# Router columns joined to the first expert matmul, gates from pairwise comparison, and one weight load cut in two

## The chip, the cores and the metric

The kernel runs on all 8 cores of one Trainium2 chip. The 64 images are shared out, 8 to a core; weights are repeated on each core and the cores do not talk to one another. The metric is the device time in microseconds of the slowest core. Instructions are issued in order on each engine (TensorE, VectorE, ScalarE, GpSimd, and SyncE for DMAs), and engines wait for one another with semaphores. In the profile they are PE, DVE, ACT, POOL and SP.

## What is computed

One layer of a vision tower on 196 patches an image (batch 64, width 192, 12 heads of 16). Cut to what matters:

```python
tokens = patches @ W_map + b_map            # 196 x 768 -> 192, class row in front, positions added
x = layernorm over the whole image(tokens) * ln_w + ln_b
h = tokens + soft_attention(x)              # q, k, v from one 16x16 matrix a head
h = concat(cls_tok, h)                      # 198 rows
h = h + fixed_point_attention(layernorm(h)) # 16-bit rounding at every step, no softmax
x = layernorm(h)
probs = softmax(x @ router_w.T + router_b)  # 8 experts
top_probs, ids = top_k(probs, 2)
w = top_probs / (sum(top_probs) + 1e-9)
h = h + sum over the two of w * (x @ expert_w[id].T + expert_b[id])
```

All eight experts are computed for every row, and the gate, zero for six of them, multiplies each.

## The kernel before

Each of the 8 images passes the stages load, embed, soft (soft attention, three groups of four heads, six pairs) and fixed attention (qkv, fixed). An image has 198 rows, worked on as two tiles of 99. For the experts the 8 x 198 = 1584 rows are moved by DMA (`move.rows`, line 905) into units of two tiles of 128 rows: six whole units 0 to 5, and unit 6 with one tile of 48 rows. So there are 13 expert tiles.

A step is named stage.step, with the image or unit behind it. `step_table` (L66 on) lists each step with its engine or engines, a nominal duration and what it must wait for. `Plan` (L253 on) turns the table into one fixed order for each engine before the kernel is built: a list scheduler that always takes the ready step of the smallest rank within a window of 100 ns, where the rank comes from the image, the length of work behind the step, and constants by stage and by step (`BACK`, `EXTRA`). It also gives out the matmul banks of PSUM: 4 banks of kind G and 2 double banks of kind S. A bank is filled by a PE step and is free again when the step named in the table has emptied it. PE steps come in three tilings of the array ("rows", "columns", "whole", `tiling_of`); the plan counts 95 ns for a change. Where the plan leaves PE idle for long it puts in filler matmuls on a tile of ones (L1201).

The work around the change, for a unit u:

- `route.bn` to `route.x3` on DVE and POOL normalise the rows, `route.pxT` turns them on PE (L953), `route.xT` copies them to `xTR`, `route.high` and `route.low` split them into two parts `xTC_high` and `xTC_low`.
- `route.prt` (`router`, L1178 and L1179) multiplies `xTR` by the router's weights `Wr`: two plain float32 matmuls of 8 columns for each tile, each recorded twice in the trace, into a G bank.
- `route.logits` (L1578) adds the bias `br`, `route.top` (L1584) finds the largest, `route.sc` (L1589) subtracts it, `route.exp` (L1320) is the exponential on ACT.
- `route.gate0` to `route.gate19` (L1600 to L1642) are 20 DVE instructions in a chain: sum, reciprocal and product of the softmax, then twice maximum, equality and a rank to break ties, then the quotient.
- `experts.pe0` to `experts.pe7` (`expert_pair`, `five_products` L1003 to L1007): for tile t = u % 2 and expert pair q = u // 2, five matmuls of 384 columns (two experts) in a G bank, weights `We_high` and `We_low`, bias in the last.
- `experts.acc0` to `experts.acc7` (L1661): two DVE instructions each, product with the gate added to `acc`. The first two wait for `route.gate19` of the unit, and only `acc` empties the bank of its `pe`.

So the gates and the expert matmuls of a unit run side by side, both behind `route.xT`. At the end of the kernel only this work is left.

At the start SP issues loads in this order: map weights and image 0, `ident`, the addends (pos, base, ln_w, ln_b), soft attention's weights `Wa_raw` (97 rows of 2304 bytes, `hiA<-w_a_dram` in the profile), image 1, then the weights of fixed attention. `setup.pwa` (L1062, L1063) on PE waits for `Wa_raw` and stands in PE's order ahead of `embed.psq` of image 0.

Of the kernel before, what the change touches and what calls it, by code (L numbers as in the profile page):

```python
# [17 lines left out]
W = 192  # L18
# [24 lines left out]
GATE_STEPS = 20  # L43
# [35 lines left out]
def step_table(images):  # L79
# [110 lines left out]
    either("route.xT", {"ACT": 610, "DVE": 700}, "route.pxT route.high-1 route.low-1 route.prt-1")  # L190
# [56 lines left out]
ODD_TILE = [f"experts.{step}{u}" for step in ("pe", "acc") for u in range(1, NE, 2)]  # L247
# [5 lines left out]
class Plan:  # L253
# [5 lines left out]
    SWITCH, LEAN = 95.0, {"DVE": 276.81}  # L259
    STAGGER, WINDOW = 19915.92, 100.0  # L260

    BACK = {"move": -97844.86, "setup": 168978.38, "load": 115247.1, "embed": -22746.77, "soft": -62191.24, "qkv": 11639.75,
            "fixed": -51938.63, "route": -941.72, "experts": 80075.29}

    EXTRA = {"load.x": 6972.36, "load.high": 23702.79, "load.low": 44505.98, "embed.ptok": 37.3, "embed.tok": 4371.62, "embed.psum": 11762.25,
             "embed.negmean": -13347.57, "embed.sq": 2468.73, "embed.psq": 3625.37, "embed.var": 9696.95, "embed.rstd": -3678.66, "embed.xc": -11922.21,
             "embed.xw": 14468.41, "embed.xn": 15628.15, "embed.pxT": -896.71, "embed.xT": 9488.28, "embed.pv": -5400.2, "embed.v": 5028.92,
             "soft.pqk": 7305.85, "soft.hi": -19308.04, "soft.q": 1543.72, "soft.k": -27570.8, "soft.pmx": -672.98, "soft.mx": 9481.9,
             "soft.n": 3787.83, "soft.pnm": -4403.63, "soft.nma": -22526.05, "soft.nmb": 10052.13, "soft.psc": -2611.33, "soft.p": -1385.88,
             "soft.pz": -1645.47, "soft.z": 2418.88, "soft.pzt": 5202.13, "soft.rden": -5788.1, "soft.hm": -1014.46, "soft.H": 14122.62,  # L270
             "qkv.bn": 6960.26, "qkv.mv": 2274.45, "qkv.var": 12894.82, "qkv.rstd": -24453.87, "qkv.scale": -7287.4, "qkv.x2a": 5130.5,
             "qkv.x": -21834.83, "qkv.pxT": 11498.35, "qkv.xT": 36017.53, "qkv.high": 6536.7, "qkv.low": -1520.85, "qkv.pqk": 8617.35,
             "qkv.qk": -1168.0, "qkv.pv": 11211.76, "qkv.v": -8310.21, "qkv.hq": -9412.18, "qkv.hk": -26267.65, "qkv.mid": -16926.64,
             "qkv.vB": -3696.71, "fixed.pst": -4243.19, "fixed.st": -357.22, "fixed.psc": -39.42, "fixed.s": -11434.29, "fixed.f": -12444.87,
# [148 lines left out]
def tower(nc, x, pos, base, ln_w, ln_b, wmap, w_a, w_b, b_b, w_p, b_p, w_r, b_r, w_e, b_e, cls, eye, out):  # L423
    images = x.shape[0]
    ctx = ExitStack()
    with ctx:
# [937 lines left out]
        def _(dve):  # L1364
# [207 lines left out]
            def logits_kept(u):  # L1572
                dve.wait_ge(*done("route.prt", u))
                if u:

                    dve.wait_ge(*done("route.exp", u - 1))
# [268 lines left out]
```

## Time and profile before

| | us |
|---|---|
| three runs, median (lowest to highest) | 357.09 (356.5 to 359.68) |
| the profiled execution's own time | 362.08 |
| span of its slowest core, core 2 | 360.3 |
| spans of all cores | 350.2 to 360.3 |

| engine, core 2 | busy us | share of the span |
|---|---|---|
| PE | 329.2 | 91% |
| DVE | 289.1 | 80% |
| ACT | 215.5 | 60% |
| POOL | 80.2 | 22% |

The span goes from the first to the last instruction; 1.8 us of the execution's time lie around it. Busy PE time is the union of overlapping matmuls with modelled ends, and includes the fillers. PEclk, or the clock, is the mean granted TensorE clock as a share of full speed: the two levels are 1.2 and 2.4 GHz, so 0.50 is the lower one throughout a stretch and 1.00 the upper.

### The profile page before, as it was taken

What the parts mean: (1) busy time and instruction counts of PE and PEld (TensorE: products, weight loads), DVE (VectorE), ACT (ScalarE), POOL (GpSimd) and SP (SyncE); (2) the same over time, 40 slices, a digit from 0 to 9 for tenths busy, and PEclk for the clock granted to TensorE, in tenths of its full rate; (3) what the DMA queues carried; (4) which work ended last, traced back from release to release, by engine and by line L of the source; (5) the groups of instructions that cost most, each with busy time, mean ns of one, the idle gap of its engine ahead of it and who ended that gap; (6) DMA issues with size and microseconds to landing.
All of it is one profiled execution on the core that took longest, in us unless ns stands there. A gap on an engine that the chain in (4) does not pass through costs nothing.

```text
span 360.3 us, 9030 instructions; the slowest of 8 cores (350.2 to 360.3 us)
## 1 busy us (share of the span) xinstructions
PE 329.2 (91%) x3144; PEld 267.0 (74%) x3144; DVE 289.1 (80%) x854; ACT 215.5 (60%) x393; POOL 80.2 (22%) x120
## 2 busy tenths in 40 slices
PE   8559888898999999989989999999999989997995
PEld 8548676586787677777767787777677779796985
DVE  6223998869688897699998898798885899888686
ACT  4117667646596879687599565589994843901100
POOL 7520453216205322143020014002100310000000
PEclk9955898596799999999999997699999999998699
DMA  6837320002002000000000000000000001000000
GB/s 173 223 89 211 99 71 23 2 2 67 2 3 70 0 11 10 13 8 2 19 2 2 20 3 0 1 2 2 25 16 15 8 11 32 22 12 30 17 8 26
DMA packets 8159, 12.14 MB, mean 34 GB/s; under 512 B 1043, under 2 KB 5231, under 8 KB 7987
## 3 DMA queue, kind: packets, MB, share of 16 engines
q1 hardware_dynamic: 8115, 11.57, 11.5%
q8 instruction: 26, 0.43, 0.5%
q14 instruction: 18, 0.15, 0.1%
HBM read 9.13 MB, written 1.22 MB: 29 GB/s over the span
## 4 chain that ended last, share of the span: by engine, by line
PE 42%; DVE 12%; issue 5%; ACT 3%; DMA 2%; SPq 1%; POOL 0%; DVEq 0%; ACTq 0%
PE G L1131 7%; PE G L953 6%; PE G L1160 4%; PE G L1003 3%; DVE acc L1661 3%; PE S L1120 3%; PE S L1027 2%; PE G L1007 2%; DMA rows<-H 2%; PE G L1005 2%; PE G L1006 2%; PE G L1004 2%; PE S L1086 1%; PE S L1109 1%; SPq L905 1%
## 5 line engine op out<-in xcount | busy, mean ns | idle before, releaser
L1440 DVE TENSOR_REDUCE nm<-S 99x4 f32<-99x788 f32 x48 | 45.8, 970 | 6.7 <-PE S L1086 6.4
L1272 ACT ACTIVATE PA<-S 99x792 f32<-99x792 f32 x48 | 38.8, 833 | 6.7 <-PE S L1109 6.3
L1661 DVE SCALAR_TENSOR_TENSOR acc<-G,gate,acc 128x192 f32<-128x192 f32 x91 | 37.7, 415 | 5.4 <-PE G L1007 3.0
L1227 ACT ACTIVATE S<-S 99x800 int16<-99x800 f32 x48 | 40.0, 835 | 3.5 <-PE S L1120 3.2
L1427 DVE SCALAR_TENSOR_TENSOR stA<-hiA,Wa,S 128x396 fp32r<-128x396 f32 x48 | 29.6, 621 | 4.4 <-ACT hiA L1227 3.8
L1027 PE MATMUL S<-xTA,Wa 64*128 64x198 f32 x192 | 27.3, 418 | 1.5 <-DVE nm L1440 1.2
L1227 ACT ACTIVATE hiA<-S 128x792 fp32r<-128x792 f32 x24 | 19.9, 830 | 11.9 <-PE S L1027 11.9
L965 PE MATMUL G<-W_map_high,XT_high 128*99 128x192 f32 x96 | 26.7, 278 | 0.2 <-issue 0.2
L1131 PE MATMUL G<-PA,vA 99*32 99x198 f32 x384 | 24.8, 375 | 1.8 <-ACT PA L1272 1.7
L966 PE MATMUL G<-W_map_low,XT_high 128*99 128x192 f32 x96 | 25.6, 267 | 0.0
L967 PE MATMUL G<-W_map_high,XT_low 128*99 128x192 f32 x96 | 25.5, 266 | 0.0
L1027 PEld LDWEIGHTS S<-xTA,Wa 64*128 64x128 f32 x192 | 19.9, 232 | 5.1 <-issue 4.2
L1131 PE MATMUL G<-SB,vB 99*32 99x200 f32 x384 | 21.6, 338 | 1.0 <-ACT z L1227 0.4
L1003 PE MATMUL G<-We_high,xTC_high 128*128 128x384 f32 x52 | 21.9, 422 | 0.6 <-DVE acc L1661 0.4
L637 ACT ACTIVATE stA<-G 2x396 fp32r<-2x396 f32 x36 | 17.6, 491 | 7.9 <-PE G L953 6.6
L1086 PE MATMUL S<-stA 64*99 64x198 f32 x192 | 19.3, 294 | 2.9 <-DVE stA L1427 1.7
L1109 PE MATMUL S<-stA 64*99 64x198 f32 x192 | 20.1, 300 | 1.7 <-DVE nm L1440 1.3
L1120 PE MATMUL S<-stB 64*99 64x200 bf16 x192 | 18.2, 265 | 1.3 <-DVE stA L1427 0.9
L1086 PEld LDWEIGHTS S<-stA 64*99 64x99 f32 x192 | 12.8, 174 | 8.2 <-issue 3.7
L640 POOL TENSOR_TENSOR XT_low<-XT,XT_high 128x588 fp32r<-128x588 f32 x9 | 12.9, 1431 | 26.3 <-DVE XT_high L637 13.7
L1109 PEld LDWEIGHTS S<-stA 64*99 64x99 f32 x192 | 13.0, 172 | 7.6 <-issue 4.0
L637 ACT ACTIVATE SB<-S 99x800 f32<-99x800 int16 x21 | 18.3, 873 | 0.3
(200 smaller groups left out, 892.5 us busy)
## 6 DMA issues: line engine op xcount, KB each, us to landing
XT<-x_dram SPq DMA_DIRECT2D x16, 294.0 KB, 3.3
SB<-w_e_dram SPq DMA_DIRECT2D x1, 1536.0 KB
out_dram<-acc SPq DMA_DIRECT2D x6, 192.0 KB, 2.0
PA<-wmap_dram SPq DMA_DIRECT2D x2, 288.0 KB, 4.6
PA<-w_b_dram SPq DMA_DIRECT2D x1, 576.0 KB
rows<-H SPq DMA_DIRECT2D x4, 74.2 KB
Wp<-w_p_dram SPq DMA_DIRECT2D x1, 288.0 KB
hiA<-w_a_dram SPq DMA_DIRECT2D x1, 218.2 KB
```

The costliest lines, as they stand in the source:

```text
L637: return nc.scalar.activation(dst, src, ACT.Copy) if self.key == "ACT" else nc.vector.tensor_copy(dst, src)
L1003: mm(dst, x_high[:, 0, rows], w_high[:, 0, columns], start=True, stop=False)
L1027: last = mm(b[:, pair, s * ROWS:(s + 1) * ROWS], Wqk[rows, g, s, :], xTA[rows, g, :], start=True, stop=True)
L1086: last = mm(s[0:T, h, t * ROWS:(t + 1) * ROWS], stA[rows, g, 0, pair, tile_rows(t)], stA[rows, g, 1, pair, :], start=True, stop=True)
L1109: last = mm(s[0:T, h, t * ROWS:(t + 1) * ROWS], stA[rows, g, 1, pair, tile_rows(t)], stA[rows, g, 0, pair, :], start=True, stop=True)
L1120: last = mm(s[0:T, h, t * 2 * TP:(t + 1) * 2 * TP], st[:, 1, t * TP:t * TP + T], st[:, 0, :], start=True, stop=True)
L1131: last = mm(b[32 * j:32 * j + 32, 0:n], v[:, t, 4 * g + j, :], weights[0:T, pair, j % 2, t, :], start=(t == 0), stop=(t == 1))
L1227: return nc.scalar.activation(dst, src, ACT.Copy, scale=scale)
L1272: nc.scalar.activation(PA[0:T, (PAIRS * i + p) % D_PARTS].rearrange("p h c r -> p h (c r)"), bank(f"soft.psc{p}", i)[0:T, :, 0:2 * ROWS], ...
L1427: v.scalar_tensor_tensor(stA[:, g, s], hiA[:, (GROUPS * i + g) % D_HIGH, :, columns], low_rows[:, s:s + 1], bank(f"soft.pqk{g}", i)[:, :, ...
L1440: v.tensor_reduce(nm[:, (GROUPS * i + g) % 2, pair], scores[:, :, :, 1:], AX.X, ALU.max, negate=True)\
L1661: v.scalar_tensor_tensor(acc[:, d, t, :], bank(f"experts.pe{u}", i)[:, e * W:(e + 1) * W], gate[:, i % D_XTC, t, 2 * q + e:2 * q + e + 1], ...
```

## The change

Three things are done, and the plan's constants are changed with them.

1. **Router.** `Wr`, `route.prt` and `route.logits` go. The router's 8 columns stand in front of the experts' in `We_high` and `We_low` (1544 columns for 1536), and the first expert matmuls of each tile (`pe0`, `pe1`) have 392 columns for 384. The bias is in the same bias rows. `experts.logit0` and `experts.logit1` copy 8 columns of PSUM to `logits`, on ACT or DVE.
2. **Gates.** The 20 chained steps become: `top`, `shift`, `exp` (ACT); `same` and `above` compare each of the 8 logits with each other one (64 results a row and tile, bfloat16); `first` (POOL or DVE) keeps equals of smaller index, `ahead` (POOL or DVE) adds, `count` sums how many stand ahead of each; `kept` keeps the exponentials of the two with fewer than 1.5 ahead; `all`, `both`, `den`, `rec`, `gate`. These belong to the stage experts, and start from `pe0` and `pe1` of the unit.
3. **Loads.** `Wa_raw` is loaded by two DMAs, 96 rows and 1 row. The loads of `Wr` and of `br` twice (with image 2) go; behind image 3 there are six DMAs for three, behind a wait for GpSimd's first constants.
4. **The plan.** A new constant `STAY` = 1913.47 lowers the rank of a PE step that has the tiling of the step before it; `BACK`, `EXTRA`, `STAGGER` and `LEAN` have other values.

```diff
-    add("route.prt", "PE", 910, "route.xT", "G", "route.logits")
-    add("route.logits", "DVE", 190, "route.prt route.exp-1")
-    add("route.top", "DVE", 190, "route.logits")
-    add("route.sc", "DVE", 190, "route.top")
-    add("route.exp", "ACT", 220, f"route.sc route.gate{GATE_STEPS - 1}-1")
-    for k in range(GATE_STEPS):
-        add(f"route.gate{k}", "DVE", 185, (f"route.gate{k - 1}" if k else "route.exp")
-            + (f" experts.acc{NE - 1}-{D_XTC} experts.acc{NE - 2}-{D_XTC}" if k == GATE_STEPS - 1 else ""))
...
         add(f"experts.acc{u}", "DVE", 850, f"experts.pe{u} " + (
-            f"experts.acc{u - 2}" if u >= 2 else f"route.gate{GATE_STEPS - 1} experts.out-{D_ACC}"))
+            f"experts.acc{u - 2}" if u >= 2 else f"experts.gate experts.out-{D_ACC}"))
+    for t in (0, 1):
+        either(f"experts.logit{t}", {"ACT": 220, "DVE": 170}, f"experts.pe{t} experts.gate-1")
+    add("experts.top", "DVE", 190, "experts.logit0 experts.logit1")
+    add("experts.shift", "DVE", 190, "experts.top")
+    add("experts.exp", "ACT", 220, "experts.shift")
+    add("experts.same", "DVE", 240, "experts.logit0 experts.logit1")
+    either("experts.first", {"POOL": 350, "DVE": 240}, "experts.same")
+    add("experts.above", "DVE", 240, "experts.logit0 experts.logit1 experts.count-1")
+    either("experts.ahead", {"POOL": 350, "DVE": 240}, "experts.above experts.first")
+    add("experts.count", "DVE", 250, "experts.ahead")
+    add("experts.kept", "DVE", 190, "experts.count experts.exp")
+    add("experts.all", "DVE", 190, "experts.exp")
+    add("experts.both", "DVE", 190, "experts.kept")
+    add("experts.den", "DVE", 190, "experts.both experts.all")
+    add("experts.rec", "DVE", 190, "experts.den")
+    add("experts.gate", "DVE", 190, f"experts.rec experts.acc{NE - 1}-{D_XTC} experts.acc{NE - 2}-{D_XTC}")
...
-    SWITCH, LEAN = 95.0, {"DVE": 276.81}
-    STAGGER, WINDOW = 19915.92, 100.0
+    SWITCH, STAY, LEAN = 95.0, 1913.47, {"DVE": 261.88}
+    STAGGER, WINDOW = 23485.8, 100.0
...
-            _, k, start, slot, e = min((rank[k], k, start, slot, e) for start, k, slot, e in found
+            _, k, start, slot, e = min((rank[k] - self.STAY * (e == "PE" and tiling_of(k[0]) == tiling), k, start, slot, e) for start, k, slot, e in found
...
-            weights([(Wa_raw, w_a)], floats_loaded)
+            weights([(Wa_raw[0:HC], w_a[0:HC]), (Wa_raw[HC:], w_a[HC:])], floats_loaded)
...
-                    weights([(Wr[:], w_r), (br[0:T], b_r), (br[T:RT], b_r[0:RT - T]), (clsrow[:, 0, :], cls)], router_loaded)
+                    weights([(clsrow[:, 0, :], cls)], router_loaded)
                 if step == "load.x1" and i == 3:
-                    weights([(We, w_e), (bias_e[0], b_e[:, 0:bias_e[0].shape[1]]),
-                             (bias_e[1], b_e[:, bias_e[0].shape[1]:])], experts_loaded)
+                    sp.wait_ge(consts_made, FIRST_CONSTS)
+                    weights([(We[:, :, NE:], w_e), (We[:, :, 0:NE], w_r),
+                             *((br[row:row + 1], b_r[0:1]) for row in (B_HIGH, B_LOW)),
+                             (bias_e[1], b_e[:, 0:bias_e[1].shape[1]]), (bias_e[2], b_e[:, bias_e[1].shape[1]:])],
+                            experts_loaded)
...
-                five_products(vacant(f"experts.pe{u}", i)[:, 0:2 * W], xTC_high[:, d], xTC_low[:, d], We_high, We_low,
-                             unit_rows(t), slice(2 * q * W, (2 * q + 2) * W)).then_inc(pe_done["experts"], 1)
...
+                first, n = (NE + 2 * q * W, 2 * W) if q else (0, NE + 2 * W)
+                five_products(vacant(f"experts.pe{u}", i)[:, 0:n], xTC_high[:, d], xTC_low[:, d], We_high, We_low,
+                              unit_rows(t), slice(first, first + n)).then_inc(pe_done["experts"], 1)
...
+            def compared(u, dst, op):
+                logits_ready(dve, u)
+                n = tiles_in(u)
+                here, other = (logits[:, 0:n].unsqueeze(axis).to_broadcast([RT, n, NE, NE]) for axis in (3, 2))
+                v.tensor_tensor(dst[:, 0:n], other, here, op).then_inc(dve_done["experts"], 1)
...
+                v.scalar_tensor_tensor(kept[:, 0:n], ahead[:, 0:n], 1.5, exps[:, 0:n], ALU.is_lt, ALU.mult)\
+                    .then_inc(dve_done["experts"], 1)
```

## Rows read from the trace of the kernel before

**Rows 1.** The cores: span and mean granted clock, slowest and fastest core.

```profile
core 2: 360.3 us, clock 0.910
...
core 5: 350.2 us, clock 0.950
```

**Rows 2.** Busy time by stretch, core 2: PE, weight loads, DVE, ACT, POOL, clock, DMA.

```profile
14.67:21.26 6.59, 0.00 (x0) 0.00 (x0) 0.16 (x1) 0.99 (x4) 1.82 (x2) 0.84 0.83 237
21.26:36.00 14.74, 13.16 (x88) 11.98 (x88) 5.79 (x8) 7.84 (x15) 2.53 (x3) 0.50 0.47 137
36.00:60.00 24.00, 19.28 (x197) 16.46 (x200) 21.54 (x40) 15.67 (x31) 9.33 (x9) 0.92 0.26 73
60.00:160.00 100.00, 94.46 (x993) 73.16 (x986) 82.30 (x205) 72.40 (x131) 31.62 (x32) 0.88 0.06 17
160.00:320.00 160.00, 154.77 (x1566) 120.67 (x1565) 139.53 (x463) 111.94 (x203) 23.30 (x31) 0.97 0.04 10
...
341.00:361.00 20.00, 15.36 (x103) 13.64 (x101) 15.05 (x65) 0.21 (x1) 0.00 (x0) 0.99 0.07 22
```

**Rows 3.** Who waited for whom: us in total, times, longest; core 2.

```profile
PE G L1062 <- DMA hiA<-w_a_dram: 6.6, 1, 6.6
...
DVE varA L1402 <- PE G L1018: 9.8, 4, 8.7
```

**Rows 4.** The start in order of time: start, us, engine, line, what.

```profile
5.15 0.71 SPq L921 DMA_DIRECT2D hiA<-w_a_dram  x1
...
11.44 0.56 DVE L1369 TENSOR_TENSOR addend<-addend,acc 99x384 f32<-99x384 f32 x1 [1.35 <-DMA lnb<-ln_b_dram]
...
21.27 0.49 PE L1062 MATMUL G<-hiA 97*64 97x64 f32 x4 [6.60 <-DMA hiA<-w_a_dram]
...
23.65 0.77 DVE L637 CAST XT_high<-XT 128x588 fp32r<-128x588 f32 x1
```

**Rows 5.** DMA issues: count, size, median us from issue to landing.

```profile
XT<-x_dram SPq DMA_DIRECT2D x16, 294.0 KB, 3.3
```

**Rows 6.** Router matmuls of unit 0 at clock 1.00, and what follows.

```profile
161.79 0.39 PE L1178 MATMUL G<-Wr,xTR 128*128 128x8 f32 x2
...
163.06 0.55 PE L953 MATMUL G<-ident,nms 99*98 99x99 f32 x4
```

**Rows 7.** The same of unit 5, and what follows.

```profile
332.44 0.43 PE L1178 MATMUL G<-Wr,xTR 128*128 128x8 f32 x2
...
334.37 0.69 PE L1003 MATMUL G<-We_high,xTC_high 128*128 128x384 f32 x1
```

**Rows 8.** DVE groups: count, busy us, mean ns, idle before.

```profile
L1474 DVE TENSOR_TENSOR hm<-G,rden 99x128 f32<-99x128 f32 x24 | 6.6, 282 | 0.2
...
L1610 DVE TENSOR_TENSOR eq<-eq,rank 128x16 f32<-128x16 f32 (+1 forms) x7 | 1.2, 168 | 0.1
```

**Rows 9.** Gate chain of unit 1 on DVE, two of its steps six apart.

```profile
199.09 0.17 DVE L1604 TENSOR_TENSOR pr<-pr,total 128x16 f32<-128x16 f32 x1
...
200.34 0.18 DVE L1616 SCALAR_TENSOR_TENSOR rest<-sel,pr 128x16 f32<-128x16 f32 x1
```

**Rows 10.** Unit 5's first logit step and its last gate step on DVE.

```profile
334.47 0.17 DVE L1578 TENSOR_TENSOR sc<-G,br 128x16 f32<-128x16 f32 x1 [1.29 <-PE G L1179]
...
344.27 0.17 DVE L1642 TENSOR_TENSOR gate<-sel,den 128x16 f32<-128x16 f32 x1
```

**Rows 11.** Matmuls in one tiling, then a change of tiling, at clock 1.00.

```profile
251.13 0.25 PE L1006 MATMUL G<-Wb_high,xTB_high 128*99 128x192 f32 x1
251.22 0.26 PE L1007 MATMUL G<-Wb_low,xTB_low 97*99 97x192 f32 x1
251.41 0.43 PE L1086 MATMUL S<-stA 64*99 64x198 f32 x4
```

**Rows 12.** Two expert matmuls one behind the other at clock 1.00.

```profile
252.42 0.34 PE L1005 MATMUL G<-We_high,xTC_low 128*128 128x384 f32 x1
252.60 0.34 PE L1006 MATMUL G<-We_high,xTC_high 128*128 128x384 f32 x1
```

More of the change, by code:

```diff
@@ L244, in tiling_of @@
     return "rows" if name in ("soft.pqk", "soft.pmx", "soft.psc", "fixed.psc") else "columns" if name.endswith(".pz") else "whole"
-ODD_TILE = [f"experts.{step}{u}" for step in ("pe", "acc") for u in range(1, NE, 2)]
+ODD_TILE = [f"experts.{step}{u}" for step in ("pe", "acc") for u in range(1, NE, 2)] + ["experts.logit1"]
 BANKS = {"G": 4, "S": 2}
@@ L258 @@
     FILLER, KEPT_FREE, FILLED = 170.0, 300.0, 0.6
-    SWITCH, LEAN = 95.0, {"DVE": 276.81}
-    STAGGER, WINDOW = 19915.92, 100.0
[L262 to L274, printed above, removed]
-             "fixed.pz": -1226.61, "fixed.z": 5766.99, "fixed.zf": 5558.05, "fixed.pout": 2871.18, "fixed.o": -15469.16, "fixed.H": -7374.78,
-             "route.bn": 6901.15, "route.mv": -22587.17, "route.var": -16339.78, "route.rstd": 3464.88, "route.x": 13761.44, "route.pxT": -8585.95,
-             "route.xT": -16298.24, "route.high": 12072.81, "route.low": -20735.97, "route.prt": 16710.48, "route.logits": 9959.14, "route.top": 9754.96,
-             "route.sc": 15283.86, "route.exp": 10929.2, "route.gate": -12360.89, "experts.pe": -1155.59, "experts.acc": 15925.45, "experts.out": 7258.65}
@@ L620, in tower @@
                   (nms[:], 0.0),
-                  *((rank[:, :, e:e + 1], float(NE - e)) for e in range(NE))]
+                  (earlier[:], 0.0), *((earlier[:, e, 0:e], 1.0) for e in range(1, NE))]
         bias_ones = [xTB_low[BIAS, 1], *(xTC_low[BIAS, d, 1] for d in range(D_XTC))]
@@ L829, in route_turned_kept @@
                 if u:
-                    for step in ("high", "low", "prt"):
+                    for step in ("high", "low"):
                         self.wait(f"route.{step}", u - 1)
@@ L865, in steps @@
                         "route.xT": self.route_turned_kept,
-                        "route.high": self.route_high, "route.low": self.route_low,
+                        "route.high": self.route_high, "route.low": self.route_low, "experts.logit": self.logits_kept,
+                        "experts.first": self.only_earlier, "experts.ahead": self.ahead_of,
                         "setup.high_map": self.either_map(self.map_high), "setup.low_map": self.either_map(self.map_low),
@@ new lines, in denominator_inverted, with gates @@
+            def denominator_inverted(u):
+                dve.wait_ge(*done("experts.den", u))
+                n = tiles_in(u)
+                v.reciprocal(den[:, 0:n], den[:, 0:n]).then_inc(dve_done["experts"], 1)
+            def gates(u):
+                dve.wait_ge(*done("experts.rec", u))
+                if u >= D_XTC:
+                    for last in (NE - 1, NE - 2):
+                        if f"experts.acc{last}" not in ODD_TILE or tiles_in(u - D_XTC) == 2:
+                            dve.wait_ge(*done(f"experts.acc{last}", u - D_XTC))
+                n = tiles_in(u)
+                v.tensor_tensor(gate[:, u % D_XTC, 0:n], kept[:, 0:n], per_expert(den, n), ALU.mult)\
+                    .then_inc(dve_done["experts"], 1)
@@ L1665, in _ @@
             first_added = sem("first_added")
+            sums = [key for key in plan.order["DVE"] if key[0].startswith("experts.acc")]
+            sums_before = {key: n for n, key in enumerate(sums, 1)}
             for stack in stackB:
@@ L1681, in _ @@
                    "route.var": lambda u: row_variance("route", u, mvC, varC, tiles_in(u)), "route.x3": route_normed,
-                   "route.logits": logits_kept, "route.top": largest_logit, "route.sc": logits_shifted, "route.gate": gates,
+                   "experts.top": largest_logit, "experts.shift": logits_shifted, "experts.count": logits_ahead,
+                   "experts.same": lambda u: compared(u, same, ALU.is_equal), "experts.above": lambda u: compared(u, above, ALU.is_gt),
+                   "experts.kept": two_kept, "experts.all": all_summed, "experts.both": both_summed,
+                   "experts.den": denominator, "experts.rec": denominator_inverted, "experts.gate": gates,
                    "experts.acc": experts_added}
```

195 lines of the change are left out of this document (94 added, 101 removed).

## The prediction

> **What bounds the kernel now.** I read the cores first. The slowest core takes 360.3 us at a mean clock of 0.910, the fastest 350.2 us at 0.950 [rows 1]. The same program thus spreads over 10 us with the TensorE clock, and the metric is the core that gets least of it. Then the busy time by stretch [rows 2]. From 60 to 320 us PE is busy for 249 of 260 us and DVE for 222: PE sets the pace there, and what it is spared is worth nearly its full time. From 36 to 60 us DVE is the fuller one (21.5 of 24 us). At the end only the last experts are left, and from 341 us to the end DVE is busy for 15.05 us, many of its steps short ones of the gates. Last the waits [rows 3]: one stands out, 6.6 us in which PE waits for soft attention's weights. No engine does much in that stretch: PE nothing, DVE 0.16 us, ACT 1 us, at 14.67 to 21.26 us [rows 2].
>
> **The start.** The weights' DMA is issued at 5.15 us. The addends issued ahead of it have landed by 11.44 us, while its own data let PE go at 21.27 us [rows 4]: 16.1 us for 218 KB. A load of image data, 294 KB, takes 3.3 us [rows 5]. So this transfer is slow by its form, 97 rows, not by its size. At the rate of the image loads the 96 rows take about 2.5 us behind the addends. That is 14 us, before PE comes to need them at 14.67 us. The 97th row is 2.3 KB. The wait of 6.6 us then goes. Next in line are `setup.pwa`, the squares' sums, and the data of image 1, whose high part DVE takes at 23.65 us [rows 4] because it is queued behind `embed.var`, for which DVE waited 8.7 us [rows 3]. DMAs are 0.83 busy in this stretch [rows 2], with the weights of fixed attention, so image 1 can be a little late. Nothing later is pinned to a clock time: the load of image 2 and the experts' weights follow the work. I take 6.0 us, with 6.6 as the top and 2 as the bottom (a new wait for image 1 in its place).
>
> The Trainium skill ("DMA: Bandwidth & Descriptors", "Why a DMA increments its semaphore by 16 and not by 1") says that a DMA is spread over the largest number of engines up to 16 that divides its slowest dimension: 97 rows use one, 96 use 16. By that rule the 96 rows need about a sixteenth of the time, and the gain is the same 6 us.
>
> From 21.26 to 36 us PE is busy 13.16 us, all at the lower clock, 1.2 GHz [rows 2], behind the idle stretch. If the clock stayed at 2.4 GHz, up to half of that, 6.6 us, would be spared. But also without the wait PE has gaps there (at the lower clock it is still 1.6 us short of full), and at twice the speed the gaps are wider, so I take 1.0 us of it, 0 and 6 as bounds.
>
> **The router.** Two tiles take PE from 161.79 to 163.06 us, 1.27 us at the upper clock [rows 6]; unit 5 takes 332.44 to 334.37, 1.9 us, at the lower [rows 7]. Units 0 to 4 lie where PE is the bound, 5 x 1.27 = 6.35 us. Added are 8 columns in 5 x 13 = 65 matmuls. One of 384 columns takes 0.18 us [rows 12], so 8 columns take 3.7 ns and all of them 0.24 us. In the stretch from 160 to 320 us PE idles only 5.2 of 160 us [rows 2], and DVE, with 139.5 us, is relieved as well. I take 5.5 us, from 3 (PE then waits for DVE) to 6.1.
>
> **The gates.** A chained step comes every (200.34 - 199.09) / 6 = 0.208 us [rows 9]. Before, a unit has 23 of them on DVE (logits, top, shift, 20 gates): 4.8 us, 33 us for seven units. After, DVE has 8 such short steps for sure (top, shift, kept, all, both, den, rec, gate), 1.7 us. The steps on 128 elements (same, above, count, and first and ahead if on DVE) do not stand in the trace. Bounds are the tensor_tensor of 16 elements, 168 ns, and one of 128 elements with a source in PSUM, 282 ns [rows 8]; I take the upper, 3 to 5 x 0.28 = 0.8 to 1.4 us. Logit copies are 0 to 2 x 0.17. So 2.5 to 3.4 us for a unit, and DVE is spared 1.4 to 2.3 us each time, 10 to 16 us in all. In the stretches where PE is the bound this pays nothing of its own; it is the cover for the router's gain above. It pays at the end. There, from 341 us, DVE does 16 steps of unit 5 and 23 of unit 6, 39 x 0.208 = 8.1 us, between its products. After, it does two units' steps at most, 5.0 to 6.8 us, and part of unit 5's earlier, since unit 5's logits came at 334.47 and its last gate only at 344.27 us [rows 10]. I take 2.5 us here, and 1.0 us for the router's 1.9 us at the lower clock in unit 5, which stands ahead of products that DVE waits for: 3.5 us, from 0 to 6.
>
> **The tilings.** Within one tiling matmuls of 192 columns come every 0.09 us, at a change it is 0.19 us [rows 11]: 0.1 us for each. The plan before has 268 changes, counted in its PE order, 27 us. `STAY` is worth 1913 ns of rank where ranks are spread by some 20,000 ns an image, so it only decides among near equals. I take 20 changes fewer, 2 us, from 0 to 5. It can also put an urgent step behind.
>
> **What speaks against it.** `pe0` and `pe1` now hold two of the four G banks until the gates are made from them, where before the gates were mostly made when the products came. One chain on DVE alone is 3.4 us, as above, and more with other DVE steps in between. The other two G banks and both S banks stay open for PE. I take a loss of 2 us over the seven units, from 0 to 20. The loads hidden under the start (router loads gone at image 2, three more DMAs at image 3), two more small pieces of bias work and GpSimd's constants are costed at nothing: SP has no wait on the path there; uncovered they would cost one short instruction of about 0.3 us each, under 2 us.
>
> **The sum.** 6.0 + 1.0 + 5.5 + 3.5 + 2.0 - 2.0 = 16.0 us off 362.08, the profiled execution's time, is 346.1, or 0.956 of it. The median of the runs before is 357.09, 5 us or 1.4% less than the profiled execution; taken at the same ratio the changed kernel is at 341.3, and I say 341.5 us.
>
> **The rivals.**
>
> - *Better clock* (12%): with the stall gone the clock stays high until steady work begins, and 5 us more are spared on the slowest core: 336 us. For it speaks the stretch at 0.50 right behind the idle one [rows 2]; against it that the clock is also low later, 0.88 over 60 to 160 us, behind gaps of DVE's making, which this change leaves.
> - *A new wait at the start* (10%): image 1 or the next weights hold PE up; the start gives 2 in place of 7 us: 346.5 us.
> - *Only the start pays* (14%): the router's time comes back as PE idle, because DVE (139.5 of 160 us) or the banks decide, and the new order gives nothing. 7 us are left, 1.9%: 350 us.
> - *The banks decide, and it is slower* (8%): PE stands still for about the whole bare chain, 3.4 us, in each of the seven units, 24 us in place of my 2. That is 18 - 24 = -6 us: 363 us. It turns slower than before when PE loses more than 18 / 7 = 2.6 us a unit. Against it: in the middle two G and two S banks stay open for the attention steps of two or three images, and only the last two units lack such cover.
> - *It does nothing that counts* (4%): a retuned order loses what was won, 357 us.
> - *A lower clock* (3%): PE does less work in the same gaps and is granted less of its clock. In 60 to 160 us, 12% of full clock are missing with PE 94% busy [rows 2]; as much again over the 160 us to 320, where 3% are missing, costs 0.09 x 160 = 14 us, and leaves 2: 355 us. The Trainium skill ("TensorE: Matmul & The Clock Gate", Part 1) has this rule, that the clock follows how busy PE was; that the lower level stands behind the idle stretch agrees.
>
> My forecast as summed (337 to 346) has 49%.
>
> **How the numbers follow.** The range takes in the forecast, the better clock, the new wait and most of "only the start pays": 334 to 351 us; outside are the slower ones and the ends, 2 in 10. One per cent is about what a measurement of this kernel can tell from no change. Faster by over 1%, under 353.5 us, are the forecast, better clock, new wait and only the start: 49 + 12 + 10 + 14 = 85%. Within 1% are nothing that counts, the lower clock and a part of the banks' case: 9%. Slower by over 1%, over 360.7 us: 6%.
>
> **What would show it.** Right: no wait of PE for `hiA<-w_a_dram`, and DVE's first `embed.var` before 18 us; L1178 gone from PE, with its first experts' matmul of a tile at most 5 ns longer; DVE busy 10 to 16 us less; comparisons of 0.2 to 0.28 us; PE in the middle still over 95% busy; the span from 320 us on shorter by 3 us. Wrong: a PE wait for image 1's data or for `load.low` at 15 to 20 us; long waits of PE for `acc` or DVE comparisons around each unit's first products, which is the banks' case; ACT or POOL steps of the chain that DVE waits for at the end; a lower clock on the slowest core than 0.91.

## The result, and the profile after

| | before | after |
|---|---|---|
| median, us | 358.38 (356.5 to 361.56, 4 runs) | 344.79 (342.8 to 349.35, 4 runs) |
| profiled execution, us | 362.08 | 344.87 |
| span, fastest to slowest core, us | 350.2 to 360.3 | 336.7 to 343.1 |
| PE / DVE / ACT / POOL busy, us | 329.2 / 289.1 / 215.5 / 80.2 | 316.0 / 281.0 / 220.6 / 80.9 |

The ratio is 0.9577, interval 0.9479 to 0.9676. The forecast was 0.956 and 341.5 us, in a range of 334 to 351. The sum comes out; several of its terms do not, and the experiments are mostly about those. In some executions cores of one die hold a lower clock than the others and the time is longer: the table's medians include such executions, while the ratios and the times given for the experiments below leave them out.

The cores after, with span and mean granted TensorE clock: the slowest, one at about the clock of the fastest core before, and two fast ones (before: [rows 1]):

```profile
core 0: 338.6 us, clock 0.954
core 1: 343.1 us, clock 0.935
...
core 5: 336.9 us, clock 0.970
...
core 7: 336.7 us, clock 0.965
```

The mean clock of the eight cores is 0.958, before it was 0.930. The spread between cores is 6 us, before 10. The slowest cores are 17.2 us apart, but not at the same clock. At nearly the same clock the difference is smaller: 350.2 us at 0.950 before (core 5 of [rows 1]) against 338.6 us at 0.954 after (core 0). Over all executions on record the cores with a mean clock of 0.955 to 0.961 have a median span of 348.1 us before and 339.4 us after, 9 us apart. The rest goes with the clock: the core that ends last had 0.910 in the profile before and has 0.935 after.

Busy time of PE, weight loads, DVE, ACT and POOL by stretch, core 1, with clock and DMA share (before: [rows 2]):

```profile
14.67:21.26 6.59, 3.78 (x44) 3.14 (x44) 2.79 (x6) 2.56 (x10) 4.43 (x9) 0.81 0.64 182
21.26:36.00 14.74, 12.71 (x109) 11.01 (x110) 10.87 (x19) 11.45 (x21) 4.72 (x5) 0.85 0.60 174
36.00:60.00 24.00, 21.60 (x189) 16.60 (x188) 19.18 (x34) 15.66 (x27) 8.76 (x6) 0.72 0.14 39
60.00:160.00 100.00, 91.94 (x992) 71.71 (x992) 82.68 (x215) 74.47 (x142) 26.36 (x28) 0.91 0.06 17
160.00:320.00 160.00, 153.40 (x1537) 120.50 (x1534) 140.34 (x433) 111.04 (x203) 24.56 (x37) 0.99 0.04 12
```

The start is no longer empty: 44 matmuls where there were none. From 21.26 to 36 us the clock is 0.85 where it was 0.50, and PE gets through 109 matmuls where it did 88. Then it is lower for a while, 0.72 from 36 to 60 us, where it was 0.92. Taken together, 21 to 60 us has a clock of 0.77 on this core and had 0.76 on core 2 before; in the mean of the eight cores it is 0.82 and was 0.77. So most of the low clock has moved to later, and little of it is gone. From 160 to 320 us PE and DVE look as before, 153 and 140 us busy of 160.

That sum hides one place. From 220 to 240 us, first before (core 2), then after (core 1), same columns:

```profile
220.00:240.00 20.00, 19.80 (x143) 15.60 (x142) 15.80 (x51) 11.65 (x23) 3.19 (x5) 0.74 0.00 1
```

```profile
220.00:240.00 20.00, 18.81 (x220) 14.21 (x221) 18.44 (x60) 17.46 (x31) 2.82 (x5) 1.00 0.04 12
```

On the eight cores PE did 143 to 193 matmuls there before, at a clock of 0.74 to 0.93, and 220 to 229 after, at 1.00 on every core. The same clock times need not hold the same work, but such a lull in the middle is not in the kernel after.

The start in order of time (start, us, engine, line; before: [rows 4]):

```profile
5.11 1.23 SPq L949 DMA_DIRECT2D hiA<-w_a_dram  x2
...
13.65 0.56 DVE L1390 TENSOR_TENSOR addend<-addend,acc 99x384 f32<-99x384 f32 x1 [3.63 <-DMA lnb<-ln_b_dram]
...
14.94 0.33 PE L1042 MATMUL G<-rowsum,ones 99*99 99x1 f32 x2 [0.99 <-DVE tok L1412]
...
15.45 0.34 PE L1093 MATMUL G<-hiA 97*64 97x64 f32 x4 [0.17 <-POOL Wa L1760]
...
17.09 0.16 DVE L1423 TENSOR_SCALAR varA<-G 99x1 f32<-99x1 f32 x1 [1.62 <-PE G L1049]
...
17.17 0.77 DVE L646 CAST XT_high<-XT 128x588 fp32r<-128x588 f32 x1
```

`hiA` is used at 15.45 us in place of 21.27: 5.8 us earlier. Image 1's high part follows at 17.17 in place of 23.65: 6.5 us earlier, with its data there in time. The addends, on the other hand, are 2.2 us later (13.65 for 11.44), and PE now waits 1 us for `tok` just ahead.

DVE and POOL groups by shape (count, busy us, mean ns, idle before and who ended it); the comparisons and sums are new:

```profile
L646 DVE CAST SB<-S 99x800 f32<-99x800 int16 x34 | 20.4, 599 | 4.5 <-ACT S L1250 4.0 <-PE G L1162 0.2
...
L1614 DVE TENSOR_TENSOR same<-logits 128x128 bf16<-128x128 f32 x6 | 1.7, 289 | 1.1 <-ACT logits L646 0.9
L1614 DVE TENSOR_TENSOR above<-logits 128x128 bf16<-128x128 f32 x6 | 1.7, 284 | 0.0
L1619 DVE TENSOR_REDUCE ahead<-above 128x16 f32<-128x128 bf16 x6 | 1.7, 282 | 0.4 <-POOL above L649 0.4
...
L649 POOL TENSOR_TENSOR same<-same,earlier 128x128 bf16<-128x128 bf16 x5 | 2.2, 436 | 25.1 <-DVE same L1614 25.1
```

The comparisons take 284 and 289 ns where 280 was taken. The Trainium skill ("VectorE: DVE Perf Modes", the section "The TRN2 errata — SBUF-src ops pay a fixed extra latency per instruction") gives a tensor_tensor add of fp32 operands as (N + 151) / 0.96 ns. By it 291 ns is the estimate for N = 128, and the trace agrees with 284 and 289.

Last the step `fixed.H` of the second block on DVE, which closes an image's attention: shortest/mean/longest ns, and when the first and the last of the eight start. First the kernel before (core 2), then after (core 1):

```profile
L1551 DVE SCALAR_TENSOR_TENSOR H<-o,H x8: 548/558/560, 131.9 to 320.4; 99x384 f32<-99x384 int32 x8
```

```profile
L1572 DVE SCALAR_TENSOR_TENSOR H<-o,H x8: 548/556/559, 113.9 to 304.8; 99x384 f32<-99x384 int32 x8
```

What lies behind the last image's is the tail: 360.3 - 320.4 = 39.9 us before, 343.1 - 304.8 = 38.3 us after (medians over the cores 37.1 and 36.4). Nearly the whole difference, 15.6 of 17.2 us between these two cores, is there before the tail begins.

### The profile page after: what moved, and what is told of

Read it like the earlier page. It is cut to its first block, busy times and chain, and to the rows that moved or that the text cites. A ratio compares the mean times of both kernels' runs of the same rounds, so it can differ in the third digit from the quotient of the medians.

```text
span 343.1 us, 8905 instructions; the slowest of 8 cores (336.7 to 343.1 us)
## 1 busy us (share of the span) xinstructions
PE 316.0 (92%) x3096; PEld 253.9 (74%) x3096; DVE 281.0 (82%) x773; ACT 220.6 (64%) x411; POOL 80.9 (24%) x129
## 4 chain that ended last, share of the span: by engine, by line
PE 63%; DVE 12%; issue 6%; ACT 5%; DMA 1%; POOL 0%; DVEq 0%; ACTq 0%; SPq 0%
PE G L1162 10%; PE G L984 9%; PE G L1034 5%; PE S L1058 5%; PE G L1191 4%; PE S L1140 4%; PE S L1117 3%; PE S L1151 3%; PE G L1038 3%; PE G L1036 3%; PE G L1037 3%; PE G L1035 3%; ACT S L1250 2%; DVE nm L1461 2%; PE G L1069 2%
## 5 line engine op out<-in xcount | busy, mean ns | idle before, releaser
L646 ACT ACTIVATE stA<-G 2x396 fp32r<-2x396 f32 x41 | 20.2, 493 | 11.1 <-PE G L984 9.4
L996 PE MATMUL G<-W_map_high,XT_high 128*99 128x192 f32 x96 | 25.6, 267 | 0.9 <-DVE negmean L1418 0.7
L1058 PE MATMUL S<-xTA,Wa 64*128 64x198 f32 x192 | 25.2, 393 | 0.5 <-ACT xTA L646 0.3
L646 DVE CAST SB<-S 99x800 f32<-99x800 int16 x34 | 20.4, 599 | 4.5 <-ACT S L1250 4.0
L1162 PE MATMUL G<-PA,vA 99*32 99x198 f32 x384 | 23.7, 362 | 0.3 <-ACT PA L1295 0.2
L1058 PEld LDWEIGHTS S<-xTA,Wa 64*128 64x128 f32 x192 | 18.4, 216 | 4.9 <-issue 4.0
L1034 PE MATMUL G<-We_high,xTC_high 128*128 128x384 f32 (+1 forms) x52 | 21.3, 409 | 0.5 <-DVE acc L1679 0.3
L1140 PEld LDWEIGHTS S<-stA 64*99 64x99 f32 x192 | 13.3, 171 | 11.2 <-issue 4.1
L649 POOL TENSOR_TENSOR H<-hm,tok 99x384 f32<-99x384 f32 x6 | 6.7, 1120 | 51.1 <-DVE hm L1495 51.1
L1224 PE MATMUL G<-ones 99*99 99x99 f32 x146 | 17.3, 278 | 1.1 <-POOL ones L1766 1.1
```

The costliest lines, as they stand in the source:

```text
L646: return nc.scalar.activation(dst, src, ACT.Copy) if self.key == "ACT" else nc.vector.tensor_copy(dst, src)
L1034: mm(dst, x_high[:, 0, rows], w_high[:, 0, columns], start=True, stop=False)
L1058: last = mm(b[:, pair, s * ROWS:(s + 1) * ROWS], Wqk[rows, g, s, :], xTA[rows, g, :], start=True, stop=True)
L1140: last = mm(s[0:T, h, t * ROWS:(t + 1) * ROWS], stA[rows, g, 1, pair, tile_rows(t)], stA[rows, g, 0, pair, :], start=True, stop=True)
L1162: last = mm(b[32 * j:32 * j + 32, 0:n], v[:, t, 4 * g + j, :], weights[0:T, pair, j % 2, t, :], start=(t == 0), stop=(t == 1))
```

## The experiments

The kernels ran in three sets on three chips. Ratios are to the kernel before of the same set. Differences to the kernel after are between medians, with 344.5 us for it, the median of its seven times here and in the last run below. Between sets a difference of 1 or 2 us is not to be trusted.

**The start.** The two DMAs alone, in the kernel before:

```diff
-            weights([(Wa_raw, w_a)], floats_loaded)
+            weights([(Wa_raw[0:HC], w_a[0:HC]), (Wa_raw[HC:], w_a[HC:])], floats_loaded)
```

> The kernel before with one edit: soft attention's weights are loaded by two DMAs of 96 rows and 1 row. The plan and every order stay as before. Theory 'the start pays': PE's wait of 6.6 us for the weights goes, image 0's turns come about 6.5 us earlier (19.8 in place of 26.3 us), and the time falls by 5 to 8 us, ratio 0.978 to 0.986 to the kernel before. Rival 'the time is made up later' (DVE or the bound of another load): the wait goes, the time falls by under 2 us, ratio over 0.994. Rival 'the clock pays too': the stretch at the lower clock behind the wait shrinks and the time falls by 9 us or more, ratio under 0.976.

Measured: 349.5 us from two times (348.77 and 350.27), ratio 0.9758 (0.9662 to 0.9853). In its order of time, start:

```profile
15.43 0.34 PE L1062 MATMUL G<-hiA 97*64 97x64 f32 x4
...
20.01 1.25 PE L953 MATMUL G<-ident,xp 99*128 99x99 f32 x6 [1.95 <-DVE xp L1413]
```

The wait for the weights is gone and no wait for image 1 takes its place. The reverse is the kernel after with one DMA again:

> The changed kernel with one edit undone: soft attention's weights in one DMA of 97 rows. Theory 'the start pays about 6 us': the wait of PE is back, 5 to 7 us, and the kernel takes 6 us more than the changed one, ratio 0.972 to 0.978 to the kernel before (the changed one has 0.958). Rival 'the start is nearly the whole gain': 0.99 or more.

Measured: 350.96 us, ratio 0.9806 (0.9748 to 0.9863), so 6.5 us more than the kernel after. Its waits have the old one again, a little longer:

```profile
PE G L1093 <- DMA hiA<-w_a_dram: 6.8, 1, 6.8
```

By the first edit the load is worth 8.7 us (the ratio, 5 to 12 by its interval), by the second 6.5 us. Whether part of that is the clock, this run was to tell. It fills the wait in the kernel before with matmuls that nobody reads:

```diff
+                for _ in range(26):
+                    mm(b[0:T, 0:T], ones[:], ones[:], start=True, stop=True)
                 pe.wait_ge(floats_loaded, 16)
```

> The kernel before with one edit: 26 filler matmuls on the tile of ones ahead of PE's wait for soft attention's weights, so that PE works through that wait instead of standing idle. The weights come as late as before. Theory 'the clock pays': the stretch at the lower clock from 19 to 36 us shrinks, and the time falls by 3 to 7 us, ratio 0.980 to 0.992. Rival 'the clock behind the wait costs nothing': PE has slack there and the ratio is 0.995 to 1.005.

Measured: 357.5 us, the middle of three times, ratio 0.995 (0.9863 to 1.0037). The interval holds no change as well as the 1 us forecast and nearly 5 us, so this term stays unmeasured in time. The clock itself tells more. The stretches up to 36 us, core 6:

```profile
14.67:21.26 6.59, 4.99 (x55) 4.80 (x54) 0.44 (x3) 0.99 (x4) 1.82 (x2) 1.00 0.89 248
21.26:36.00 14.74, 12.10 (x88) 11.08 (x88) 5.80 (x8) 7.65 (x15) 2.54 (x3) 0.58 0.49 163
```

On all eight cores the clock is 1.00 while the wait is filled. Behind it, from 21.26 to 36 us, it is 0.58 to 0.88, where it was 0.50 to 0.70 on the cores before. So the clock falls there also when PE was at work just ahead, only less.

**The router.** The kernel after with matmuls of 8 columns on constants ahead of `pe0` and `pe1` of each unit, which are then overwritten. The old router's seven turns were 6.5 x 1.27 = 8.3 us ([rows 6]; the last unit has one tile), and these are meant to be as many:

```diff
+                if q == 0:
+                    mm(b[:, 0:NE], ident[:], ident[:, 0:NE], start=True, stop=False)
+                    mm(b[:, 0:NE], ident[0:WB], ident[0:WB, 0:NE], start=False, stop=True)
```

> The changed kernel with PE's work for the router put back: ahead of each tile's first expert matmuls PE does the router's two float32 matmuls of 8 columns (on constant tiles of the same size, the result is overwritten). 13 tiles, 0.64 us each at the upper clock, 8.3 us of PE. Theory 'PE is the bound in the middle': the kernel takes 5 to 8 us more than the changed one, ratio 0.972 to 0.981 to the kernel before. Rival 'PE's time is not what counts, DVE or the banks decide': 0 to 2 us more, 0.958 to 0.964.

Measured: 350.54 us, ratio 0.9789 (0.9747 to 0.983): 6.1 us more than after. Its PE groups by shape (busy us, mean ns; the two overlap in part, so that their sum is above 8.3):

```profile
L1204 PE MATMUL G<-ident 128*128 128x8 f32 x26 | 4.4, 243 | 0.2 <-POOL xTC_low L649 0.2
L1205 PE MATMUL G<-ident 64*128 64x8 f32 x26 | 5.2, 271 | 0.0
```

About 0.7 us of time for each us of PE. The router's term was 5.5 us for 6.35 us of PE in the middle, and this bears it out as a size. It says PE's time counts; it does not say that DVE's does not.

**The gates.** The kernel after with one more DVE step behind each of 11 steps of a unit's chain, on 16 spare elements, 77 in all. At a slot of 0.21 us each [rows 9] that would be 16 us of DVE, what the prediction gave as the upper end of DVE's relief:

```diff
+                    made(u)
+                    dve.wait_ge(*done(name, u))
+                    v.tensor_tensor(spare_out[:], rows_spare[:], rows_spare[:], ALU.add).then_inc(extra, 1)
+                    extras[0] += 1
+                    dve.wait_ge(extra, extras[0])
```

> The changed kernel with the number of DVE steps of the old gates put back: behind each of the 11 DVE steps of a unit's gates one more small DVE instruction (16 elements, on spare tiles), and DVE waits for its end: 77 more, 0.2 us each, 15 us of DVE. Theory 'PE is the bound, DVE's relief pays only at the end': 2 to 5 us more than the changed kernel, ratio 0.963 to 0.972. Rival 'DVE is the bound as much as PE': 9 us or more, ratio 0.983 and up. Rival 'DVE's relief pays nowhere': within 1 us, under 0.961.

Measured: 368.4 us, ratio 1.0219 (1.0169 to 1.0269). That is 24 us more than after, for steps counted as 16 us of DVE. The group itself, and the slowest core:

```profile
L1693 DVE TENSOR_TENSOR spare_out<-rows_spare 128x16 f32<-128x16 f32 x77 | 13.5, 175 | 2.7
```

```profile
core 5: 366.7 us, clock 0.922
```

The 16 us are too few, because the edit also makes DVE wait for the end of the step ahead. The same two steps on core 5, first of the kernel after:

```profile
175.69 0.28 DVE L1614 TENSOR_TENSOR above<-logits 128x128 bf16<-128x128 f32 x1
175.89 0.36 DVE L646 COPY zA<-G 128x198 f32<-128x198 f32 x1
```

then with the extra step:

```profile
178.74 0.27 DVE L1616 TENSOR_TENSOR above<-logits 128x128 bf16<-128x128 f32 x1
179.05 0.17 DVE L1693 TENSOR_TENSOR spare_out<-rows_spare 128x16 f32<-128x16 f32 x1
179.26 0.36 DVE L648 COPY zA<-G 128x198 f32<-128x198 f32 x1
```

Without a wait `zA` starts 0.08 us before `above` has ended, 0.20 us behind its start. With the extra step it is 0.52 us, so this one costs DVE 0.32 us. At the 69 places of this core where DVE waits for no other engine the mean is 0.28 us, and 77 of them are 22 us. The kernel thus pays 24 us for 22 us of DVE: DVE's time counts about one for one.

Then the chain of work that ended last, share of the span by engine, of the kernel after:

```profile
PE 63%; DVE 12%; issue 6%; ACT 5%; DMA 1%; POOL 0%; DVEq 0%; ACTq 0%; SPq 0%
```

and with the extra steps:

```profile
PE 46%; DVE 25%; issue 10%; ACT 5%; POOL 1%; DMA 0%; DVEq 0%; ACTq 0%; SPq 0%
```

The chain passes over to DVE: 12% of 343 us is 41, 25% of 367 us is 92. All cores have lost clock too, from 0.958 in the mean to 0.925. The stretch from 160 to 320 us, same columns as the table by stretch above:

```profile
160.00:320.00 160.00, 148.81 (x1450) 113.07 (x1447) 133.96 (x423) 108.65 (x195) 20.25 (x31) 0.93 0.03 9
```

PE still shows 93% busy, as if it were the bound. But it did 1450 matmuls for 1537, at a clock of 0.93 for 0.99. A PE share of over 90% does not rule out that another engine sets the pace, as time at a low clock counts as busy too.

Is it the length of the chain, with the two banks held meanwhile, or just DVE's time? The same number of steps (76), but behind the experts' products, where they lengthen no chain of the gates:

```diff
+                for _ in range(2 if u >= 4 else 1):
+                    dve.wait_ge(*done(f"experts.acc{u}", i))
+                    v.tensor_tensor(spare_out[:], rows_spare[:], rows_spare[:], ALU.add).then_inc(extra, 1)
```

> The changed kernel with 76 extra small DVE instructions of the same kind as in the run with extra gate steps (16 elements, spare tiles, DVE waits for the end of each), but behind the experts' products (one behind acc0 to acc3, two behind acc4 to acc7 of each tile): DVE loses the same 15 us, the chain from logits to gate does not get longer. Theory 'DVE time is the bound, wherever it is': 18 us or more over the changed kernel, ratio 1.00 and up. Theory 'the chain is what costs, because it holds PE's banks': 3 to 9 us over it, ratio 0.960 to 0.978.

Measured: 370.1 us from one time, no interval. Taken as it stands this is the same 25 us off the chain as on it, but the cores say otherwise. In each of its six executions two or four cores have a clock of 0.86 to 0.89 and take 364 to 371 us. The others, at 0.92 to 0.96, take 356 to 362 us. In the run with the longer chain all cores are alike: 360 to 368 us at 0.91 to 0.94. One of those at the higher clock, and its stretch from 160 to 320 us:

```profile
core 5: 359.1 us, clock 0.951
...
160.00:320.00 160.00, 147.40 (x1484) 112.49 (x1482) 141.90 (x439) 108.31 (x196) 21.97 (x33) 1.00 0.04 11
```

The clock stays at 1.00 here where it was 0.93 above. Cores at 0.955 to 0.961 have a median of 357.3 us, 18 us more than the 339.4 us of the kernel after at the same clock. By the same count as above the 76 steps take DVE 21 us (by the median, 0.27 us) to 25 us (by the mean, 0.33 us). So DVE's time alone costs 18 us, most of what was added. In the chain the same number of steps costs some 6 us more, with a lower clock on every core. Whether the two banks held meanwhile are the reason is not shown: PE waited 1.5 us for `acc` ahead of its experts' matmuls in that run, 0.3 us in the kernel after.

The same in the kernel before, 77 steps behind `gate4` to `gate14`:

> The kernel before with 11 extra small DVE instructions in each unit's gates (behind gate4 to gate14, DVE waits for the end of each), 77 in all, as in the changed kernel's run. In this kernel the gates run beside the expert matmuls and hold no bank of PE. Theory 'the chain costs by the banks it holds': 0 to 7 us over the kernel before, ratio 1.00 to 1.02. Theory 'DVE time is the bound': 15 us and more, ratio 1.04 and up.

Measured: 382.6 us, ratio 1.0706 (1.0541 to 1.0871), 25 us over the kernel before; between the medians of all cores, 373.9 and 353.0 us, it is 21 us. DVE was as tight in the old kernel and the old place.

**The order.** The kernel after with the constants of before (`STAY` 0, and the old `BACK`, `EXTRA`, `STAGGER`, `LEAN` for every step that existed; the new steps keep theirs):

```diff
-    SWITCH, STAY, LEAN = 95.0, 1913.47, {"DVE": 261.88}
-    STAGGER, WINDOW = 23485.8, 100.0
+    SWITCH, STAY, LEAN = 95.0, 0.0, {"DVE": 276.81}
+    STAGGER, WINDOW = 19915.92, 100.0
```

> The changed kernel with the plan's constants of the kernel before (BACK, EXTRA, STAGGER, LEAN; STAY 0); only the new steps keep their new constants. Table, router columns, pairwise gates and both DMAs stay. Theory 'the new constants matter little by themselves, 2 us': ratio 0.960 to 0.968. Rival 'the order carries a large part of the gain': 6 us or more over the changed kernel, ratio 0.975 and up; then the old constants do not suit the new steps, and the gates' chain stands in the way of PE's banks.

Measured: 360.6 us from two times, ratio 0.9992 (0.9915 to 1.0069). The new steps in an order by the old constants give back everything, 16 us, the start's gain too. And `STAY` alone:

```diff
-    SWITCH, STAY, LEAN = 95.0, 1913.47, {"DVE": 261.88}
+    SWITCH, STAY, LEAN = 95.0, 0.0, {"DVE": 261.88}
```

> The changed kernel with STAY at 0 in place of 1913, all other constants as changed. The PE order then has 271 changes of tiling, the changed one 269, the kernel before 268. Prediction's step 'STAY spares 20 changes, 2 us': 2 us more than the changed kernel. Theory 'STAY spares no changes, but the constants were fitted around it': the time is worse by 3 to 10 us, ratio 0.961 to 0.985, by the order alone. Rival 'it does nothing': 0.950 to 0.958.

Measured: 364.0 us, ratio 1.0185 (1.0019 to 1.0351), 19 us more than after. It is not the tilings. Counted in the PE order of the plans, there are 268 changes before, 269 after, 271 with `STAY` at 0 and 275 with the old constants. Six changes of 0.1 us [rows 11] are 0.6 us. What changes is which steps meet. The plan's own end time (`Plan.time`) had both orders worse than that of the kernel after, though by less than was measured: 325.3 us for the kernel before, 319.0 after, 326.7 with `STAY` at 0, 330.7 with the old constants. The stretch from 180 to 240 us, first of the kernel after:

```profile
180.00:240.00 60.00, 58.37 (x630) 45.27 (x629) 53.50 (x164) 43.19 (x79) 10.68 (x16) 1.00 0.03 8
```

then with the old constants (core 7):

```profile
180.00:240.00 60.00, 56.95 (x512) 41.95 (x511) 43.84 (x128) 35.44 (x64) 10.49 (x15) 0.80 0.01 4
```

DVE drops from 53.5 to 43.8 us and PE from 630 matmuls to 512, at a clock of 0.80 in place of 1.00. PE is 95% busy all the same. The last third of it is the lull that the kernel before has at the same place:

```profile
220.00:240.00 20.00, 19.79 (x128) 14.75 (x128) 8.71 (x20) 8.42 (x15) 2.13 (x3) 0.56 0.00 1
```

PE reads 99% busy there at nearly the lower level, and DVE and ACT wait for it; the longest wait is DVE's of 3.3 us for `rden`. Core 7 is the worst. Core 2 has a clock of 0.94 from 180 to 240 us and still does only 543 matmuls, so most of the loss does not need the low clock. Over the whole kernel the waits that stand out are these (who waited, for whom, us in total, times, longest); the two lower ones lie behind 300 us:

```profile
DVE rden L1488 <- PE G L984: 10.3, 10, 3.3
...
ACT logits L646 <- DVE acc L1679: 6.7, 2, 5.1
...
PE G L984 <- DVE den L1649: 3.0, 1, 3.0
```

With `STAY` at 0 the same sort of stretch lies from 120 to 180 us (core 3):

```profile
120.00:180.00 60.00, 55.31 (x513) 40.41 (x512) 44.85 (x121) 36.75 (x71) 13.50 (x15) 0.80 0.02 7
```

against the kernel after:

```profile
120.00:180.00 60.00, 54.73 (x597) 42.43 (x594) 49.47 (x126) 46.60 (x94) 15.27 (x16) 0.94 0.02 7
```

Then the reverse question, what the new order is worth with the old costs: the kernel after with one DMA, the router's matmuls and the 77 steps, all three together.

> The changed kernel's order with all three costs put back: one DMA for soft attention's weights, the router's matmuls on constant tiles ahead of each tile's first expert matmuls, and one more DVE instruction behind each step of the gates. What is left of the difference to the kernel before is the order of the new plan. If the three parts add up (6 to 8, 7 to 8 and 2 to 5 us) and the order is worth nothing, the ratio is 0.995 to 1.01. If the new order is worth 5 us by itself: 0.98 to 0.99. If the order is worse by itself: over 1.01.

Measured: 384.9 us, ratio 1.0646 (1.059 to 1.0702). The single costs nearly add up: 344.5 + 6.5 + 6.1 + 24 = 381.1. So these four stand against each other:

| | order by the old constants | order by the new constants |
|---|---|---|
| old costs | 361.7 (kernel before) | 384.9 (costs put back by hand) |
| new steps | 360.6 | 344.5 (kernel after) |

Neither the steps nor the constants alone give anything; together they give 17 us. The upper right field is an imitation (the extra work is not in its plan), so 23 us is what a cost costs that the order was not made for.

**Fewer steps still.** The kernel after without `all` and `den`, 14 DVE steps fewer; it leaves the 1e-9 of the denominator out:

> The changed kernel without the steps all and den: the gates are divided by the sum of the two kept exponentials alone, the 1e-9 of the reference's quotient is left out. Two DVE steps a unit fewer, 14 in all, 2.9 us of DVE; one of the two is in the chain. The order of all else stays. If what 77 added steps cost (24 us, 0.32 us each) holds for steps taken away: 4.4 us less than the changed kernel, ratio 0.941. If the changed kernel is at its balance, where PE is the bound and DVE has just room: within 1.5 us, ratio 0.950 to 0.958.

Measured: 345.53 and 350.29 us, ratio 0.9719 (0.9583 to 0.9855). By the slowest core this settles nothing, as the clocks of its cores in the profiled execution go from 0.877 to 0.960. At an equal clock it does tell: its cores at 0.955 to 0.961 have a median of 339.2 us, the kernel after 339.4. The 4.4 us expected from the cost of added steps are not there. In the order fitted to it, the kernel after has just room for its DVE steps: more of them cost in full, fewer give nothing.

**The kernel after again**, beside the second set:

> The changed kernel as it is, run on the chip of the three others of this call, as their yardstick. All theories: 0.958 to the kernel before, within 0.01.

Measured: 343.7 us, ratio 0.9526 (0.9473 to 0.9579). No version tried is faster.

## Why the prediction was right, and where its steps failed

**Start, 6.0 + 1.0: right in time, not in the clock's reason.** The turn came 5.8 to 6.5 us earlier, and the edit is worth 6.5 us one way and 8.7 us by the ratio the other way. There was no new wait for image 1. The 1.0 for the clock was put down to the idle stretch. With that stretch filled the clock fell behind it all the same, to 0.58 to 0.88, and with the stretch gone the low clock came mostly later. From 21 to 60 us the clock rose from 0.77 to 0.82 in the mean of the cores; an estimate from that is 0.05 x 39 = 1.9 us at most.

**Router, 5.5: right in size.** 6.1 us for 8.3 us of matmuls. L1178 is gone from PE.

**"PE sets the pace there", and DVE's relief "pays nothing of its own": the step that failed.** Steps that take DVE 22 us cost 24 us in the chain; as many cost 18 us outside of it at an equal clock, and 21 to 25 us in the kernel before. The prediction read PE's 249 of 260 us against DVE's 222, [rows 2], and took the fuller engine as the bound. The other reading was open: the DVE slot of a short step is 0.208 us [rows 9] where the busy time is 0.17, so DVE's busy share understates what it is taken up, and PE's overstates it, as it contains time at a low clock. By the runs a microsecond added to either engine is paid for to seven tenths or more. That a microsecond taken from DVE is paid back is not shown: 14 steps fewer in the kernel after gave nothing.

**DVE busy, 10 to 16 us less: 8.1.** The instructions of the gates and logits on DVE went from 161 to 81 and their durations from 27.4 to 16.2 us, 11.2 us less, and the comparisons cost what was taken, to 3%. But a short step partly overlaps its neighbour, so that taking it away lowers the busy time by less than its duration. The plan also moved steps that either engine may take, and in both directions: 7 more conversions of scores to DVE (34 for 27), 5 fewer into `stA` (7 for 12) and 4 fewer into `stackB` (8 for 12).

**Gates at the end, 3.5: too much.** 1.6 us between the slowest cores, 0.7 between medians. The same relief came with more work: the tail from the last `fixed.H` on holds 56 products' instructions on DVE, before 50. The order ends the attention sooner and leaves more experts for the end.

**Tilings, 2.0: wrong.** One change more, not 20 fewer. `STAY` is worth 19 us, though by the order. "It only decides among near equals" was right of the rank and says nothing of what follows: one other choice shifts every later one.

**Banks, -2.0: not needed.** PE waited 0.3 us for `acc` ahead of its experts' matmuls:

```profile
L1034 PE MATMUL G<-We_high,xTC_high 128*128 128x384 f32 x39 | 15.7, 403 | 0.4 <-DVE acc L1679 0.3
L1034 PE MATMUL G<-We_high,xTC_high 128*128 128x392 f32 x13 | 5.6, 428 | 0.1
```

**The order, priced at nothing: wrong.** In the sum the new constants were 2 us of tilings and otherwise free. The old constants with the new steps are at 0.9992, 16 us over the kernel after.

How can the sum be right, then? Start and router were forecast at 12.5 us and measured 6.5 + 6.1 = 12.6. The other 3.5 us, end and tilings less banks, were not where they were looked for; DVE's relief in the middle, the order and the better clock, together priced at 1 us, were in their place, by luck of about the right size together. Put back one by one in the new order, the costs weigh 6.5 + 6.1 + 24 = 36.6 us, twice the 17 us that the change gives, so no sum of terms is an account of the 17 us. What stays open is how much of the order's effect is waits and how much the clock behind them, since no run holds one of the two still. The cores at 0.955 to 0.961 give a hint: with the old constants they take 347.0 us, 7.6 us more than the kernel after at that clock, about half of the 16 us.

Of the rivals, the better clock was the nearest to what came. Measured between cores of equal clock the change gives 9 us, and the rest of the gain, 6 to 8 us, goes with a slowest core that is granted more: so the clock brought more than the 1.0 us of the sum. The reason given for it is not borne out: with the idle stretch alone filled, the ratio was 0.995. The rise is later. From 60 to 160 us the mean clock of the eight cores went from 0.91 to 0.95, from 160 to 320 us from 0.98 to 1.00, and whether it is a cause there or a consequence of an order with fewer waits is not shown. The Trainium skill ("TensorE: Matmul & The Clock Gate", Part 1) has the clock follow how busy PE was. The stretches at 0.80 agree as far as they did 14 and 19% fewer matmuls, though a low clock itself makes for fewer. The busy share does not tell them apart: it was 92 and 95%, and 99% at a clock of 0.56.

## What to carry to other kernels

Before an engine at 87% beside one at 97% is credited with nothing, add a known amount to it: a few dozen spare steps tell in one run whether its time counts, and here it counted nearly in full. Take the amount from the trace of that run, not from the step's busy time, as a wait for the step ahead costs too. Where a fixed order is worked out from durations, a change of the steps is judged only with an order fitted to them: the same steps were worth about 0 or 17 us. Where the slowest core is the metric and the clocks of the cores differ, compare cores of the same clock too. And look at the number of rows of each early load: one row too many made 218 KB take 16 us where 294 KB take 3.3.

## What had not been expected of the hardware

- A DVE step of 175 ns busy takes DVE 0.28 us in the mean when it waits for the step ahead and the next one waits for it, since a step that waits for nothing starts about 0.08 us before the one ahead has ended. 77 of them cost the kernel 24 us, 0.31 us each, while the mean granted clock falls from 0.958 to 0.925.
- PE reads 95% busy at a granted clock of 0.80 and 97% at 1.00, with 512 and 630 matmuls in 60 us. Count the matmuls, not the share.
- With PE kept at work at a clock of 1.00 for the 6.6 us ahead, the clock of the next 15 us was still 0.58 to 0.88.
- One tensor_tensor of 128 bfloat16 elements is 436 ns on POOL in the mean of five; the one time that the plan gave the same step to DVE it took 218.
